# A two-block graph network on one core: where the last block's closing steps stand at the seam of the two attention layers

## Chip, core and metric

The kernel runs on one NeuronCore of a Trainium2 chip. The metric is device time in microseconds (us) of one execution. Step numbers v and unit numbers g below are the kernel's own. Times with a decimal point and four leading digits (1103.62) are positions in the profiled execution, counted from the start of its span.

## What is computed

The input is x (3327 x 256, float32) and a sparse 0/1 adjacency (3327 x 3327). A first block (a gated graph convolution with masked attention) gives x1. The second block, where the change lies, is two attention layers over h = relu(layernorm(x1)); its result is added to x1:

```python
def _gat_layer(x, W, adj):
    proj = x @ W
    Wh, Ws = jnp.split(proj, 2, axis=-1)
    scores = Wh @ Ws.T
    a = jax.nn.softmax(scores, axis=-1) * adj
    out = a @ Wh
    out = out + x
    return jax.nn.leaky_relu(out, NEG_SLOPE)
x = inputs
for l in range(W_stack.shape[0]):       # two layers
    x = _gat_layer(x, W_stack[l], adj)
```

## The kernel before, in words

Rows are padded to 26 tiles of 128. A block b is 256 query rows (13 blocks in a layer, 26 in both), a unit u is 256 key rows (13 units), and g = 13 b + u numbers the 338 score tiles of both layers. Every matrix product is done in three passes of float32r (high by high, high by low, low by high), so each operand is kept as a high part (written by ScalarE) and a low part (the difference, written by VectorE). A product group of 256 x 256 is 12 matmuls on TensorE.

Each engine has its own program, written out by hand as a loop over steps v; the engines meet only at semaphores. In a step, TensorE makes the scores of one unit (`scores`, recorded at L1104 in the helper `product3`) and the weighted sum of a unit 16 places earlier (`weigh`, L1302 to L1305). In between, VectorE keeps the running maximum, ScalarE copies the scores out, GpSimd subtracts the row maximum (L420), ScalarE takes the exponential (L594), VectorE masks and sums (L937, L947), ScalarE writes the high part (L600) and GpSimd the low part (L427).

A block closes so: `turn_sum` (TensorE, L1331) transposes the folded sums, `row_sum` (VectorE, L957 and L962) adds them and takes the reciprocal, `spread_rec` (ScalarE, L614) spreads it, `turn_sum_back` (TensorE, L1337) transposes it back, `keep_rec` (ScalarE, L620) copies it out, `weighted` (VectorE, L971) scales the accumulated sum into the tile Y, `residual` twice (VectorE, L977) adds the high and the low part of the layer's input, `leaky` (VectorE, L982) applies the slope, `x2_high` (ScalarE, L630) and `x2_low` (VectorE, L987) write the split result, for block 12 straight into XT in SBUF. Other blocks of layer one go through DRAM instead.

The two layers join at steps 181 to 188. The scores of unit 181 (the last unit of layer two's first block, b = 13) need x2 of block 12, the last one of layer one; its sum ends with `weigh(168)` at step LAST1 = 184. A gap of four steps (GAP) stands there, in which there are no other scores, and the Wh projections 13 to 25 of layer two (`project_wh`, L1104; high part `wh_high`, ScalarE L565; low part `wh_low`, VectorE L894) are laid into it by the table WH_AT:

```python
WH_AT |= {181: (13,), 182: (14,), 183: (15,), 184: (16, 17, 18, 19, 20, 21), 185: (22,), 186: (23, 24), 187: (25,)}
```

`project_wh(n)` for n from 17 on waits (L1258) until the low part of projection n - 2 is written; two PSUM banks take turns. At step 184 TensorE runs `turn_sum(12)`, `weigh(168)`, projections 16 to 21, and then `turn_sum_back(12)`. At step 185 it runs `scores(181)`, which waits for `x2_low` of block 12 (L1279), then projection 22; at step 186 `scores(182)`, `turn_max(13)` (L1313, waits for the folded maximum, L922), projection 23, `turn_max_back(13)` (L1319), projection 24. On ScalarE and VectorE each `wh_high(n)` and `wh_low(n)` of a step stands at the step's end; `keep_rec`, `weighted`, `residual`, `leaky`, `x2_high` and `x2_low` of block 12 stand in step 185, ahead of projection 22's parts. The maximum of unit 181 (L914, L915) and its fold (L922) stand in step 186, behind them. GpSimd's first subtraction of layer two (L420, g = 169) waits for the maximum of block 13 (`keep_max`, L610), and the exponential of g = 169 also for the low parts of all Wh projections (L593). SP loads the adjacency three units ahead (L312); it has no other transfer to issue in these steps.

Of the kernel before, what the change touches and what calls it, by code (L numbers as in the profile page):

```python
# [17 lines left out]
PAIRS = T // 2  # L18
# [52 lines left out]
def a_step(g):  # L71
    return g + LAG + GAP * (g >= CH)
# [5 lines left out]
LAST1 = a_step(CH - 1)  # L78

S_END = {s_step(UNITS * b + UNITS - 1): b for b in range(LAYERS * PAIRS)}  # L80
A_END = {a_step(UNITS * b + UNITS - 1): b for b in range(LAYERS * PAIRS)}

Q_AT = {s_step(UNITS * b + 9): b + 1 for b in range(LAYERS * PAIRS - 1)}
WH_AT = {13: (6, 7, 8), 14: (9, 10), 15: (11, 12)}
# [4 lines left out]
def two_graph_blocks(nc, xt, adjt, wx, rows, wst, out):  # L89
    ctx = ExitStack()  # L90
    with ctx:
# [185 lines left out]
        def wh_bank(n):  # L277
            u = n % UNITS
            if n < UNITS:
                return 4 + u % 2  # L280
            return 5 if u < 4 else 2 + u % 2
# [156 lines left out]
        def _(act):  # L438
# [121 lines left out]
            def wh_high(n):  # L560
                l, u = n // UNITS, n % UNITS
                act.wait_ge(wh_mm, n + 1)
                if l:
                    act.wait_ge(av_mm, CH - UNITS + u + 1)
                nc.scalar.activation(RA[:, 2 * u:2 * u + 2, 0:D],  # L565
                                     PS[:, wh_bank(n), :].rearrange("p (h c) -> p h c", h=2), ACT.Copy)\
                  .then_inc(wh_hi, 1)
# [20 lines left out]
            def exponent(g):  # L588
                act.wait_ge(sub_d, g + 1)
                if g >= 2:  # L590
                    act.wait_ge(sum_d, g - 1)
                if g == CH:
                    act.wait_ge(wh_lo, LAYERS * UNITS)  # L593
                nc.scalar.activation(PS[:, 2 + g % 2, :], RING[g % SLOTS], ACT.Exp).then_inc(exp_d, 1)  # L594

            def high(g):
                act.wait_ge(mask_d, g + 1)
                if g >= 3:
                    act.wait_ge(av_mm, g - 2)
                nc.scalar.activation(HI[g % 3], WA[g % 2], ACT.Copy).then_inc(hi_d, 1)  # L600
# [5 lines left out]
            def keep_max(b):  # L606
                act.wait_ge(t2_mm, b + 1)
                if b:
                    act.wait_ge(sub_d, UNITS * b)
                nc.scalar.activation(MB, PS[:, 6, 256:512], ACT.Copy).then_inc(mb_d, 1)  # L610
# [5 lines left out]
            def keep_rec(b):  # L616
                act.wait_ge(t4_mm, b + 1)
                if b:
                    act.wait_ge(y_d, b)
                nc.scalar.activation(RINB, PS[:, 7, 256:512], ACT.Copy).then_inc(rinb_d, 1)  # L620
# [66 lines left out]
            for v in range(STEPS):  # L687
                s, x, e = S_AT.get(v), A_AT.get(v + 1), S_AT.get(v - 1)
                if S_END.get(v - 2) is not None:
                    keep_max(S_END[v - 2])  # L690
                if A_END.get(v - 1) is not None:
                    keep_rec(A_END[v - 1])
                if x is not None:
                    exponent(x)
                if e is not None:
                    evict(e)
                if x is not None:
                    high(x)
                if S_END.get(v - 1) is not None:
                    spread_max(S_END[v - 1])  # L700
                if A_END.get(v) is not None:
                    spread_rec(A_END[v])
                if v in Q_AT:
                    q_high(Q_AT[v])
                if v == 154:
                    act.wait_ge(q_mm, PAIRS)
                    act.wait_ge(wh_mm, PAIRS)
                    nc.scalar.activation(WX[:, 0, :, D:2 * D], MS, ACT.Copy).then_inc(w_hi, 1)
                    nc.scalar.activation(WX[:, 0, :, 0:D], WRAW1[:, 1, :, 0:D], ACT.Copy).then_inc(w_hi, 1)
                b = A_END.get(v - 1 if v - 1 == LAST1 else v - 2)  # L710
                if b is not None and (b < PAIRS - 1 or v - 1 == LAST1 and b < PAIRS):
                    x2_high(b)
                for n in WH_AT.get(v, ()):
                    wh_high(n)
                if v == 2:
                    normalise1(PAIRS - 1)
                if v == X12_AT:
                    xt_high(PAIRS - 1)

        @block.vector  # L720
        def _(dve):
# [137 lines left out]
            for p in range(PAIRS):  # L859
# [18 lines left out]
                if p in LN_CHAIN:  # L878
                    i = LN_CHAIN[p]
# [10 lines left out]
            def wh_low(n):  # L890
                u = n % UNITS
                dve.wait_ge(wh_hi, n + 1)
                to = RA[:, 2 * u:2 * u + 2, :]
                nc.vector.tensor_tensor(to[:, :, D:2 * D], PS[:, wh_bank(n), :].rearrange("p (h c) -> p h c", h=2),  # L894
                                        to[:, :, 0:D].bitcast(F32), ALU.subtract).then_inc(wh_lo, 1)
# [156 lines left out]
            for v in range(STEPS):  # L1052
                x, e = A_AT.get(v + 1), S_AT.get(v - 1)
                if e is not None:
                    maximum(e)
                if S_END.get(v - 1) is not None:
                    fold_max(S_END[v - 1])
                if A_END.get(v - 1) is not None:
                    weighted(A_END[v - 1])
                if x is not None:  # L1060
                    mask(x)
                if A_END.get(v - 1) is not None:
                    residual(A_END[v - 1], 0)
                if x is not None:
                    total(x)
                if A_END.get(v - 1) is not None:
                    residual(A_END[v - 1], 1)
                if S_END.get(v - 1) is not None:
                    row_max(S_END[v - 1])
                if A_END.get(v + 1) is not None:  # L1070
                    fold_sum(A_END[v + 1])
                if A_END.get(v) is not None:
                    row_sum(A_END[v])
                b = A_END.get(v - 1 if v - 1 == LAST1 else v - 2)
                if b is not None and (v - 1 == LAST1 or b != PAIRS - 1):
                    leaky(b)
                if v in Q_AT:
                    q_low(Q_AT[v])
                if v == 154:
                    dve.wait_ge(w_hi, 4)  # L1080
                    nc.vector.tensor_tensor(WX[:, 1, :, D:2 * D], MS, WX[:, 0, :, D:2 * D].bitcast(F32),
                                            ALU.subtract).then_inc(wx_ready, 1)
                    nc.vector.tensor_tensor(WX[:, 1, :, 0:D], WRAW1[:, 1, :, 0:D], WX[:, 0, :, 0:D].bitcast(F32),
                                            ALU.subtract).then_inc(wx_ready, 1)
                b = A_END.get(v - 1 if v - 1 == LAST1 else v - 2)
                if b is not None and (b < PAIRS - 1 or v - 1 == LAST1 and b < PAIRS):
                    x2_low(b)
                for n in WH_AT.get(v, ()):
                    wh_low(n)
                if v == X12_AT:  # L1090
                    xt_low(PAIRS - 1)
                b = A_END.get(v - 3)
                if b is not None and b >= PAIRS:
                    result(b)

        @block.tensor
        def _(pe):
# [236 lines left out]
            def turn_sum_back(b):  # L1334
                pe.wait_ge(bcr_d, b + 1)
                for h in range(2):
                    last = nc.tensor.transpose(PS[:, 7, (2 + h) * P:(3 + h) * P], BCR[:, h, :], IDN[:, :])  # L1337
                last.then_inc(t4_mm, 1)
# [25 lines left out]
            for v in range(STEPS):  # L1364
                s, a = S_AT.get(v), A_AT.get(v)
                if v in Q_AT:
                    project_q(Q_AT[v])
                if v == X12_AT:
                    transpose_x(PAIRS - 1)
                if s is not None:  # L1370
                    scores(s)
                if S_END.get(v - 1) is not None:
                    turn_max(S_END[v - 1])
                if A_END.get(v) is not None:
                    turn_sum(A_END[v])
                b = A_END.get(v - 3)
                if b is not None and b >= PAIRS:
                    turn_out(b)
                if a is not None:
                    weigh(a)  # L1380
                if S_END.get(v - 1) is not None and not WH_AT.get(v):
                    turn_max_back(S_END[v - 1])
                for i, n in enumerate(WH_AT.get(v, ())):
                    project_wh(n)
                    if i == 0 and S_END.get(v - 1) is not None:
                        turn_max_back(S_END[v - 1])
                if A_END.get(v) is not None:
                    turn_sum_back(A_END[v])


# [34 lines left out]
```

## Time and profile before

| | |
|---|---|
| median of 3 runs | 1650.37 us (1650.23 to 1650.54) |
| the profiled execution's own time | 1650.44 us |
| its span (first to last instruction) | 1648.6 us |
| mean granted TensorE clock of the span | 0.993 |
| TensorE busy | 95% |
| VectorE busy | 72% |
| ScalarE busy | 66% |
| GpSimd busy | 60% |

The span is 1.84 us shorter than the execution's own time. In a timeline a row is: start (us from the span's start), duration (us), engine, source line, operation, written tile and read tiles, count, and in brackets the engine's idle time ahead of it with the instruction that ended it. Consecutive matmuls of one line are merged into one row; a matmul's modelled end lies after the start of the next, so the step from one group to the next is read from the starts. PE is TensorE, DVE is VectorE, ACT is ScalarE, POOL is GpSimd.

### The profile page before, as it was taken

The page shows a single profiled execution, that of the slowest core. Times are in us where ns is not written, and L with a number is a line of the kernel's source. Part 1 is how long each engine was busy: PE and PEld are TensorE (multiplying, and loading weights), DVE is VectorE, ACT ScalarE, POOL GpSimd, SP SyncE. Part 2 cuts the span into 40 slices and gives each one's busy share as a digit, 9 for nine tenths or more (in the row PEclk, how much of TensorE's full clock was granted, in tenths as well). Part 3 has the DMA queues.
Part 4 walks back from the last instruction along what each step waited for, and adds up shares of the span by engine and source line. Part 5 has one row for each costly group of instructions (what it writes and reads, how often), then busy time and mean ns, then how long its engine had stood idle before and what let it go on. Part 6 is the DMA issues. An engine that isn't in the chain of part 4 may idle for free.

```text
span 1648.6 us, 34734 instructions
## 1 busy us (share of the span) xinstructions
PE 1570.8 (95%) x12902; PEld 1544.9 (94%) x12902; DVE 1184.1 (72%) x2138; ACT 1086.5 (66%) x2115; POOL 996.7 (60%) x874
## 2 busy tenths in 40 slices
PE   5899999999999999999999999989999999999984
PEld 5899999999999999999999999979999999999984
DVE  6556766766675677777777778746777777777774
ACT  4679898989984566666666666636666666666653
POOL 1112222222210588888888888827888888888886
PEclk9999999999999999999999999999999999999998
DMA  4124444554430133333333335412333333333332
GB/s 144 39 52 116 121 118 117 135 133 117 122 85 26 56 97 97 96 96 97 97 96 97 98 96 207 136 32 81 100 97 96 101 100 97 102 97 97 97 103 71
DMA packets 88665, 163.35 MB, mean 99 GB/s; under 512 B 9265, under 2 KB 19376, under 8 KB 88240
## 3 DMA queue, kind: packets, MB, share of 16 engines
q1 hardware_dynamic: 60624, 113.41, 23.3%
q0 software_dynamic: 24336, 44.31, 11.0%
q10 hardware_dynamic: 3536, 3.41, 0.6%
q8 instruction: 102, 1.67, 0.4%
q14 instruction: 67, 0.55, 0.1%
HBM read 147.99 MB, written 13.11 MB: 98 GB/s over the span
## 4 chain that ended last, share of the span: by engine, by line
PE 74%; POOL 10%; issue 8%; DVE 3%; ACT 3%; DMA 0%; POOLq 0%; DVEq 0%; SPq 0%; ACTq 0%
PE PS L1104 26%; PE PS L1302 8%; PE PS L1305 7%; PE PS L1304 7%; POOL FR L427 5%; PE PS L1177 5%; PE PS L1174 5%; PE PS L1176 5%; PE PS L1175 5%; PE PS L1173 5%; POOL X L420 4%; DVE AF L937 1%; ACT FR L600 1%; ACT ROW L620 1%; POOL PAB L420 0%
## 5 line engine op out<-in xcount | busy, mean ns | idle before, releaser
L1104 PE MATMUL PS<-FR,RB 128*128 128x256 f32 x4056 | 541.3, 283 | 9.4 <-DVE RB L987 5.4
L427 POOL TENSOR_TENSOR FR<-AF,FR 128x512 fp32r<-128x512 f32 x338 | 449.7, 1330 | 162.9 <-ACT FR L600 162.9
L1104 PEld LDWEIGHTS PS<-FR,RB 128*128 128x128 f32 x4056 | 501.8, 189 | 18.1 <-ACT X L582 10.7
L420 POOL TENSOR_TENSOR X<-X,ROW 128x512 f32<-128x512 f32 x294 | 397.1, 1351 | 70.4 <-ACT ROW L610 70.4
L1302 PE MATMUL PS<-FR,RA 128*128 128x256 f32 x1352 | 389.0, 288 | 26.1 <-POOL FR L427 26.0
L1305 PE MATMUL PS<-FR,RA 128*128 128x256 f32 x1352 | 379.7, 281 | 0.0
L1304 PE MATMUL PS<-FR,RA 128*128 128x256 f32 x1352 | 378.9, 280 | 0.0
L1302 PEld LDWEIGHTS PS<-FR,RA 128*128 128x128 f32 x1352 | 254.3, 188 | 37.8 <-POOL FR L427 35.5
L937 DVE TENSOR_TENSOR AF<-PS,AJ 128x512 f32<-128x512 f32 x338 | 231.3, 684 | 79.5 <-ACT PS L594 78.5
L393 POOL DMA_DIRECT2D STGT<-adjt x169 | 90.3, 535 | 295.9 <-PE PS L1177 295.9
L582 ACT ACTIVATE X<-PS 128x512 f32<-128x512 f32 x271 | 161.1, 595 | 159.0 <-DVE AF L912 154.4
L600 ACT ACTIVATE FR<-AF 128x512 fp32r<-128x512 f32 x338 | 214.0, 633 | 74.1 <-DVE AF L937 72.3
L1304 PEld LDWEIGHTS PS<-FR,RA 128*128 128x128 f32 x1352 | 254.8, 188 | 0.0
L1305 PEld LDWEIGHTS PS<-FR,RA 128*128 128x128 f32 x1352 | 254.7, 188 | 0.0
L912 DVE TENSOR_TENSOR AF<-PS,AF 128x512 f32<-128x512 f32 x286 | 196.3, 687 | 74.9 <-PE PS L1104 71.9
L947 DVE TENSOR_TENSOR AF<-PS,AF 128x512 f32<-128x512 f32 x312 | 212.1, 680 | 0.0
L594 ACT ACTIVATE PS<-X 128x512 f32<-128x512 f32 x294 | 174.2, 593 | 50.9 <-POOL X L420 50.1
L1173 PE MATMUL PS<-RA,FR 128*128 128x258 f32 x676 | 192.1, 284 | 2.0 <-DVE FR L807 2.0
L1177 PE MATMUL PS<-RB,STGT 128*128 128x258 f32 x676 | 192.9, 285 | 0.0
L1174 PE MATMUL PS<-RA,FR 128*128 128x256 f32 x676 | 192.3, 284 | 0.0
L1176 PE MATMUL PS<-RB,STGT 128*128 128x258 f32 x676 | 192.2, 284 | 0.0
L1175 PE MATMUL PS<-RA,FR 128*128 128x258 f32 x676 | 191.3, 283 | 0.0
(138 smaller groups left out, 2378.0 us busy)
## 6 DMA issues: line engine op xcount, KB each, us to landing
AJ<-adjt SPq DMA_DIRECT2D x338, 256.0 KB, 2.7
STGT<-adjt POOLq DMA_DIRECT2D x169, 256.0 KB, 3.0
xt_scratch<-ROW SPq DMA_DIRECT2D x12, 512.0 KB, 2.6
RB<-xt_scratch SPq DMA_DIRECT2D x12, 512.0 KB, 4.9
x_scratch<-X ACTq DMA_DIRECT2D x13, 256.0 KB, 2.2
ROW<-x_scratch SPq DMA_DIRECT2D x13, 256.0 KB, 3.3
out<-ROW SPq DMA_DIRECT2D x12, 256.0 KB, 3.3
X<-xt SPq DMA_DIRECT2D x1, 1536.0 KB, 11.4
```

The source lines that it names most:

```text
L420: nc.gpsimd.tensor_tensor(slot, slot, MB.unsqueeze(1).broadcast_to([P, 2, 256]), ALU.subtract)\
L427: nc.gpsimd.tensor_tensor(LO[g % 2], WA[g % 2], HI[g % 3].bitcast(F32), ALU.subtract)\
L937: nc.vector.tensor_tensor(WA[g % 2], PS[:, 2 + g % 2, :], ADJ[g % NADJ], ALU.mult).then_inc(mask_d, 1)
L1104: last = nc.tensor.matmul(out, stationary(a, k), moving(b, k), start=(k == 0 and i == 0), stop=(k == K - 1 and i == 2))
L1173: nc.tensor.matmul(e_to[:, 0:GX], e_hi, RA[:, j, 0:GX], start=first, stop=False)
L1174: nc.tensor.matmul(e_to[:, 0:D], e_hi, RA[:, j, GX:GX + D], start=False, stop=False)
L1175: nc.tensor.matmul(e_to[:, 0:GX], e_lo, RA[:, j, 0:GX], start=False, stop=final)
L1176: nc.tensor.matmul(a_to[:, 0:GX], adj, G[:, j, 0:GX], start=first, stop=False)
L1177: last = nc.tensor.matmul(a_to[:, 0:GX], adj, G[:, j, GX:2 * GX], start=False, stop=final)
L1302: nc.tensor.matmul(to, w_hi_, hi, start=(u == 0 and h == 0 and d == 0), stop=False, skip_group_check=True)
L1304: nc.tensor.matmul(to, w_hi_, lo, start=False, stop=False, skip_group_check=True)
L1305: last = nc.tensor.matmul(to, w_lo_, hi, start=False, stop=final, skip_group_check=True)
```

## The change

`turn_sum_back(12)` moves on TensorE from behind projection 21 to behind projection 16. ScalarE does `keep_rec(12)` behind `wh_high(16)` and `x2_high(12)` behind `wh_high(18)`. VectorE does `weighted(12)` and the first `residual` behind `wh_low(16)`, the second `residual` and `leaky(12)` behind `wh_low(17)`, and `x2_low(12)` behind `wh_low(18)`. All of it is then in step 184; nothing else moves, no wait and no instruction is added or dropped.

```diff
 @block.scalar
-                if A_END.get(v - 1) is not None:
+                if A_END.get(v - 1) is not None and v - 1 != LAST1:
                     keep_rec(A_END[v - 1])
...
-                b = A_END.get(v - 1 if v - 1 == LAST1 else v - 2)
-                if b is not None and (b < PAIRS - 1 or v - 1 == LAST1 and b < PAIRS):
+                b = A_END.get(v - 2)
+                if b is not None and b < PAIRS - 1:
                     x2_high(b)
-                for n in WH_AT.get(v, ()):
+                for i, n in enumerate(WH_AT.get(v, ())):
                     wh_high(n)
+                    if v == LAST1 and i == 0:
+                        keep_rec(A_END[v])
+                    if v == LAST1 and i == 2:
+                        x2_high(A_END[v])
 @block.vector
-                if A_END.get(v - 1) is not None:
+                if A_END.get(v - 1) is not None and v - 1 != LAST1:
                     weighted(A_END[v - 1])
...
-                if A_END.get(v - 1) is not None:
+                if A_END.get(v - 1) is not None and v - 1 != LAST1:
                     residual(A_END[v - 1], 0)
...
-                if A_END.get(v - 1) is not None:
+                if A_END.get(v - 1) is not None and v - 1 != LAST1:
                     residual(A_END[v - 1], 1)
...
-                b = A_END.get(v - 1 if v - 1 == LAST1 else v - 2)
-                if b is not None and (v - 1 == LAST1 or b != PAIRS - 1):
+                b = A_END.get(v - 2)
+                if b is not None and b != PAIRS - 1:
                     leaky(b)
...
-                b = A_END.get(v - 1 if v - 1 == LAST1 else v - 2)
-                if b is not None and (b < PAIRS - 1 or v - 1 == LAST1 and b < PAIRS):
+                b = A_END.get(v - 2)
+                if b is not None and b < PAIRS - 1:
                     x2_low(b)
-                for n in WH_AT.get(v, ()):
+                for i, n in enumerate(WH_AT.get(v, ())):
                     wh_low(n)
+                    if v == LAST1 and i == 0:
+                        weighted(A_END[v])
+                        residual(A_END[v], 0)
+                    if v == LAST1 and i == 1:
+                        residual(A_END[v], 1)
+                        leaky(A_END[v])
+                    if v == LAST1 and i == 2:
+                        x2_low(A_END[v])
 @block.tensor
                     project_wh(n)
                     if i == 0 and S_END.get(v - 1) is not None:
                         turn_max_back(S_END[v - 1])
+                    if i == 0 and v == LAST1:
+                        turn_sum_back(A_END[v])
-                if A_END.get(v) is not None:
+                if A_END.get(v) is not None and v != LAST1:
                     turn_sum_back(A_END[v])
```

## Rows read from the trace of the kernel before

**Rows 1.** The page, section 4: the chain that ended last, shares by engine and line
```profile
PE 74%; POOL 10%; issue 8%; DVE 3%; ACT 3%; DMA 0%; POOLq 0%; DVEq 0%; SPq 0%; ACTq 0%
```

**Rows 2.** Waits, all engines, 1080 to 1125: who waited for whom, total, times, longest
```profile
POOL X L420 <- ACT ROW L610: 28.6, 1, 28.6
...
PE PS L1104 <- DVE RB L987: 5.4, 1, 5.4
```

**Rows 3.** Timeline of TensorE, 1084 to 1126
```profile
1088.62 9.34 PE L1104 MATMUL PS<-WX,RB 128*128 128x256 f32 x72
1097.79 0.38 PE L1337 MATMUL PS<-IDN,ROW 128*128 128x128 f32 x2
1103.62 2.90 PE L1104 MATMUL PS<-FR,RB 128*128 128x256 f32 x12 [5.45 <-DVE RB L987]
1106.32 2.27 PE L1104 MATMUL PS<-WX,RB 128*128 128x256 f32 x12
1108.43 1.57 PE L1104 MATMUL PS<-FR,RB 128*128 128x256 f32 x12
1111.19 0.44 PE L1313 MATMUL PS<-IDN,ROW 128*128 128x128 f32 x2 [1.19 <-DVE ROW L922]
1111.38 1.66 PE L1104 MATMUL PS<-WX,RB 128*128 128x256 f32 x12
...
1115.95 1.58 PE L1104 MATMUL PS<-WX,RB 128*128 128x256 f32 x12
1117.37 1.67 PE L1104 MATMUL PS<-FR,RB 128*128 128x256 f32 x12
```

**Rows 4.** Timeline of VectorE, 1088 to 1130
```profile
1090.86 0.69 DVE L894 TENSOR_TENSOR RA<-PS,RA 128x512 fp32r<-128x512 f32 x1 [2.13 <-ACT RA L565]
...
1098.62 0.69 DVE L894 TENSOR_TENSOR RA<-PS,RA 128x512 fp32r<-128x512 f32 x1 [0.74 <-ACT RA L565]
1099.23 0.68 DVE L971 TENSOR_TENSOR AF<-PS,ROW 128x512 f32<-128x512 f32 x1
1099.94 1.42 DVE L977 TENSOR_TENSOR AF<-AF,RB 128x512 f32<-128x512 f32 x2
1101.39 0.69 DVE L982 SCALAR_TENSOR_TENSOR AF<-AF 128x512 f32<-128x512 f32 x1
1102.78 0.69 DVE L987 TENSOR_TENSOR RB<-AF,RB 128x512 fp32r<-128x512 f32 x1 [0.69 <-ACT RB L630]
1109.26 0.69 DVE L894 TENSOR_TENSOR RA<-PS,RA 128x512 fp32r<-128x512 f32 x1 [5.79 <-ACT RA L565]
```

**Rows 5.** Timeline of ScalarE, 1088 to 1130
```profile
1088.77 0.42 ACT L614 ACTIVATE ROW<-COL 128x256 f32<-128x256 f32 x1 [1.29 <-DVE COL L962]
1090.23 0.60 ACT L565 ACTIVATE RA<-PS 128x512 fp32r<-128x512 f32 x1 [1.04 <-PE PS L1104]
1091.66 0.60 ACT L565 ACTIVATE RA<-PS 128x512 fp32r<-128x512 f32 x1 [0.83 <-PE PS L1104]
...
1098.48 0.38 ACT L620 ACTIVATE ROW<-PS 128x256 f32<-128x256 f32 x1
1102.12 0.63 ACT L630 ACTIVATE RB<-AF 128x512 fp32r<-128x512 f32 x1 [3.25 <-DVE AF L982]
1108.63 0.60 ACT L565 ACTIVATE RA<-PS 128x512 fp32r<-128x512 f32 x1 [5.88 <-PE PS L1104]
```

**Rows 6.** Windows: stretch, its length, busy us of each engine, granted clock, DMA
```profile
1088.60:1097.80 9.20, 9.05 (x75) 8.70 (x74) 3.51 (x6) 3.41 (x6) 0.00 (x0) 1.00 0.01 2
...
1103.60:1106.30 2.70, 2.68 (x12) 2.70 (x13) 0.00 (x0) 0.00 (x0) 0.00 (x0) 0.50 0.00 0
1106.30:1108.40 2.10, 2.10 (x14) 2.10 (x13) 0.00 (x0) 0.00 (x0) 0.00 (x0) 0.64 0.00 0
...
1111.20:1116.00 4.80, 4.80 (x41) 4.80 (x42) 1.75 (x4) 2.15 (x5) 0.32 (x1) 1.00 0.02 3
...
1180.00:1220.00 40.00, 39.78 (x336) 39.34 (x335) 31.68 (x51) 24.79 (x45) 33.62 (x27) 1.00 0.35 99
```

## The prediction

> **What bounds the kernel now.** I read the chain that ended last first: TensorE carries 74% of it [rows 1], so a stretch in which TensorE stands still is paid in full unless something else is late behind it. The windows of layer two show the same from near: in 1180 to 1220 TensorE is busy 39.78 of 40 us [rows 6]. Then the waits around the seam of the layers: TensorE waits once, 5.4 us, for the low part of block 12's result (L987) [rows 2]. Its next longest there is 1.19 us [rows 3]. GpSimd idles 28.6 us until the row maximum of block 13 is kept [rows 2], so it has nothing queued that a shorter wait could run into.
>
> The timelines show what the 5.4 us are made of. TensorE runs projections 16 to 21 from 1088.62, turns the reciprocal back at 1097.79 and then has only `scores(181)`, which starts at 1103.62 [rows 3]. Between these stands one chain, with no other work beside it: ScalarE keeps the reciprocal (1098.48), VectorE scales (1099.23), adds twice (1099.94), applies the slope (1101.39), ScalarE writes the high part (1102.12), VectorE the low one (1102.78, done 1103.47) [rows 4, 5]. Its input, the spread reciprocal, was ready at 1088.77 + 0.42 = 1089.19 [rows 5], nine microseconds before it was used.
>
> The idle time costs a second time. The 24 matmuls behind it run from 1103.62 to 1108.43, 4.81 us [rows 3], and the granted clock is 0.50 and then 0.64 there [rows 6]: the lower level, 1.2 GHz, and then a mix with 2.4 GHz. A group of 12 at full clock takes 1117.37 - 1115.95 = 1.42 us [rows 3]. So 4.81 - 2.84 = 1.97 us are lost to the clock after TensorE had stood for 5.45 us.
>
> **The change, part by part.** I walk the three engines through step 184 again, from the same start, with durations of these rows. Seven spacings are needed:
> - from a projection's start to the start of its `wh_high`: 1090.23 - 1088.62 = 1.61 us [rows 3, 5];
> - from there to `wh_low`: 1090.86 - 1090.23 = 0.63, and 0.69 for it [rows 4, 5];
> - from the end of `wh_low(n-2)` to the projection n that waits for it: the run of six took 1097.79 - 1088.62 = 9.17 us instead of 6 x 1.42 = 8.52 [rows 3]. The 0.65 over are two waits of 0.32 (projections 18 and 20), which puts the release at 0.22 us after the end;
> - VectorE operations that don't need each other follow at 0.61 us (1099.23 - 1098.62), dependent ones at 0.71 [rows 4];
> - leaky's end to `x2_high` 0.04, which takes 0.63, then 0.03 to `x2_low`, 0.69 [rows 4, 5];
> - the two transposes delay what is behind them by 1111.38 - 1111.19 = 0.19 us [rows 3];
> - ScalarE operations back to back save some 0.1 us each: 1098.48 starts before the one ahead of it has ended. I use that for `keep_rec` alone.
>
> Times below leave out the leading 10.
>
> TensorE: projection 16 from 88.62 to 90.04. The turn back finds the reciprocal ready since 89.19 (0.85 us of slack) and takes until 90.23. Projection 17 starts at 90.23 and its high part at 91.84.
>
> VectorE and ScalarE: `wh_low(16)` 90.86 to 91.55; `keep_rec` 90.7 to 91.1, under it; `weighted` 91.47 to 92.15; first `residual` 92.18 to 92.87; `wh_low(17)` 92.79 to 93.48, where it would have been free to start at 92.47; second `residual` 93.40; `leaky` 94.11 to 94.80; `wh_low(18)` 94.72 to 95.41; `x2_high` 94.84 to 95.47; `x2_low` 95.50 to 96.19; `wh_low(19)` 96.11 to 96.80, of which TensorE sees nothing.
>
> TensorE again, each projection held by its own group's end or by the low part two back: 18 at 91.77 (waits 0.12), 19 at 93.70 (waits 0.51, for `wh_low(17)` behind the two new operations), 20 at 95.63 (waits 0.51, for `wh_low(18)`), 21 at 97.05 (limit 97.02: just not held). So `scores(181)` can start at 98.47, and its input has been there since 96.19, 2.3 us early. The Wh run thus ends 98.47 - 97.79 = 0.68 us later than before, 0.19 of it the turn back, the rest the four VectorE operations between low parts.
>
> The gain of the first term is 1103.62 - 1098.47 = 5.15 us. No idle time longer than about half a microsecond is then ahead of `scores(181)`. Waits of 0.32 us stand already in the run with a granted clock of 1.00 over 9.2 us, and a wait of 1.19 at 1111.19 is followed by a clock of 1.00 [rows 3, 6]. So I take the clock as kept: the second term is the 1.97 us.
>
> **What is late next.** Projection 22 starts at 99.89, its high part at 101.50, its low part at 102.13 (1109.26 before [rows 4]). The maximum of unit 181 stands behind this low part in VectorE's order, so it and its fold, for which TensorE waits at 1111.19 [rows 3], move with the low part: 1109.26 - 1102.13 = 7.13 us, the sum of the two terms. TensorE idles there again, some 1.3 us in place of 1.19. From there on every engine meets the same order of work with the same distances: the kept maximum, GpSimd's restart, the first weighted sum. SP has only adjacency loads, each bound to the mask of an earlier unit, so they shift too. Nothing on GpSimd's or SP's queue is moved past. Block 12's result goes to SBUF, with no transfer. So I carry the 7.1 us to the end.
>
> Sum: 1650.44 - 5.15 - 1.97 = 1643.3 us for the profiled execution, whose span would be 1641.5. It stood 0.07 us above the median of the runs, which I neglect: 1643.3.
>
> **Bounds.** The moved operations' cost to TensorE doesn't stand in the trace. At best the three waits vanish (1.14 us): 1642.2. At worst each moved VectorE operation, and the wait for `x2_high`, is paid in full by the projections: 1103.47 - 1099.23 = 4.24 us in place of the 0.49 that I count [rows 4], or 3.75 more: 1647.1. I take my value since the rows give each start; it lies about a fifth of the way from the best end. The clock's term lies between 0 and 1.97 unless it falls where it was full.
>
> **Rivals.**
> - *The inserted work holds the Wh run.* VectorE is in order, so `x2_low` waiting for `x2_high` also holds `wh_low(19)`, and that TensorE. For it: the slack at projection 21 is 0.03 us. Against it: a slip of a few tenths costs only as much. Full price 1647.1; 7%.
> - *The clock isn't regained.* The idle time goes but the groups behind run at the lower level, from another cause than the 5.45 us. Against it: full clock after the 1.19 us [rows 6]. 1643.3 + 1.97 = 1645.3; 6%.
> - *Slower than before: the clock falls inside the Wh run.* Three short waits stand there instead of two, and longer, within 6 us, and then one of 1.3. If TensorE drops to the lower level at projection 19, each group costs 1103.62 to 1106.32 = 2.70 us instead of 1.42 [rows 3], 1.28 more; from the sixth such group on (7.12 / 1.28 = 5.6) the change loses. Nine groups give 1643.3 + 11.5 = 1654.8. Against it: 0.32 us waits with clock 1.00 [rows 6]. 3%. The Trainium skill, TensorE: Matmul & The Clock Gate, section A second HAM failure mode, states that short idles between matmul groups that cycle through PSUM banks can make the clock swing between its two levels. Row and rule differ for the waits seen so far; the longer ones decide.
> - *Nothing.* Something later (a load, GpSimd) sets the time, and the gain is given back: about 1650; 4%. Against it: GpSimd's 28.6 us of idle and TensorE's 99% in layer two [rows 2, 6].
>
> **How the numbers follow.** The forecast case has 80%, between 1642.2 and 1644.8. The first and second rival reach to 1647.1 and 1645.3. The range 1641.9 to 1645.8 takes in the best bound with 0.3 for the spread of the runs, the clock rival and the smaller part of the first rival. A measurement can tell 0.2%, 3.3 us: the limit is 1647.1. Faster 0.92, the same 0.05 (nothing, and the first rival's worst end), slower 0.03.
>
> **What would show it.** Right: TensorE's longest wait between 1088 and 1110 is about half a microsecond; `turn_sum_back` starts at 1090.04; `scores(181)` starts at 1098.5 with no idle before it and takes 1.42 us to the next group; granted clock 1.00 throughout; L1313 at 1104.1 with some 1.3 us idle; all later rows earlier by 7.1. Wrong: a wait on L987 that remains; projections 19 to 21 spaced by much over 1.9 us; a clock under 1.00 in 1093 to 1105; or a distance from L1313 to the span's end that isn't 1648.6 - 1111.19 = 537.4 us.

## The result, and the profile after

The changed kernel takes 1643.45 us (median of 6 runs, 1642.21 to 1643.69), the kernel before beside it 1649.9 us (6 runs, 1648.07 to 1650.54). The ratio is 0.9965, with a 95% interval of 0.9955 to 0.9974: faster by 4.3 to 7.4 us. The profiled execution took 1643.23 us, its span is 1641.4 us where that of before was 1648.6: 7.2 us less.

The page of the changed kernel, section 5, has the same group as before at the head of TensorE's matmuls, with its line number moved by 12. First before, then changed:

```profile
L1104 PE MATMUL PS<-FR,RB 128*128 128x256 f32 x4056 | 541.3, 283 | 9.4 <-DVE RB L987 5.4
```
```profile
L1116 PE MATMUL PS<-FR,RB 128*128 128x256 f32 x4056 | 539.9, 282 | 4.1 <-ACT X L582 1.8
```

Its idle time is 4.1 us instead of 9.4, and what ended most of it is no longer the split result. TensorE's waits in the changed kernel, 1080 to 1120 (who waited for whom, total, times, longest):

```profile
PE PS L1314 <- POOL FR L427: 1.5, 2, 0.9
PE PS L1325 <- DVE ROW L926: 1.2, 1, 1.2
PE PS L1116 <- ACT X L582: 1.2, 1, 1.2
PE PS L1116 <- DVE RA L898: 0.5, 2, 0.3
```

The 5.4 us of [rows 2] are gone. New are two waits of 0.3 us for low parts of Wh. Where TensorE was, timeline of the changed kernel:

```profile
1088.61 1.58 PE L1116 MATMUL PS<-WX,RB 128*128 128x256 f32 x12
1090.03 0.38 PE L1349 MATMUL PS<-IDN,ROW 128*128 128x128 f32 x2
1090.16 3.19 PE L1116 MATMUL PS<-WX,RB 128*128 128x256 f32 x24
1093.62 1.65 PE L1116 MATMUL PS<-WX,RB 128*128 128x256 f32 x12 [0.27 <-DVE RA L898]
1095.55 3.06 PE L1116 MATMUL PS<-WX,RB 128*128 128x256 f32 x24 [0.28 <-DVE RA L898]
1098.45 1.56 PE L1116 MATMUL PS<-FR,RB 128*128 128x256 f32 x12
1099.85 1.57 PE L1116 MATMUL PS<-WX,RB 128*128 128x256 f32 x12
1101.26 1.59 PE L1116 MATMUL PS<-FR,RB 128*128 128x256 f32 x12
1104.01 0.44 PE L1325 MATMUL PS<-IDN,ROW 128*128 128x128 f32 x2 [1.17 <-DVE ROW L926]
...
1112.99 1.68 PE L1116 MATMUL PS<-FR,RB 128*128 128x256 f32 x12 [1.15 <-ACT X L582]
1115.32 0.36 PE L1314 MATMUL PS<-FR,RA 128*128 128x256 f32 x1 [0.65 <-POOL FR L427]
```

Against [rows 3]: `scores(181)` starts at 1098.45 instead of 1103.62, with no idle time ahead of it. It and projection 22 together take 1101.26 - 1098.45 = 2.81 us instead of 4.81. `turn_max(13)` starts 7.18 us earlier behind the same wait. VectorE in between:

```profile
1090.86 0.69 DVE L898 TENSOR_TENSOR RA<-PS,RA 128x512 fp32r<-128x512 f32 x1 [2.13 <-ACT RA L565]
1091.47 0.68 DVE L975 TENSOR_TENSOR AF<-PS,ROW 128x512 f32<-128x512 f32 x1
1092.18 0.69 DVE L981 TENSOR_TENSOR AF<-AF,RB 128x512 f32<-128x512 f32 x1
1092.79 0.68 DVE L898 TENSOR_TENSOR RA<-PS,RA 128x512 fp32r<-128x512 f32 x1
1093.39 0.68 DVE L981 TENSOR_TENSOR AF<-AF,RB 128x512 f32<-128x512 f32 x1
1094.11 0.69 DVE L986 SCALAR_TENSOR_TENSOR AF<-AF 128x512 f32<-128x512 f32 x1
1094.72 0.68 DVE L898 TENSOR_TENSOR RA<-PS,RA 128x512 fp32r<-128x512 f32 x1
1095.50 0.69 DVE L991 TENSOR_TENSOR RB<-AF,RB 128x512 fp32r<-128x512 f32 x1
1096.11 0.68 DVE L898 TENSOR_TENSOR RA<-PS,RA 128x512 fp32r<-128x512 f32 x1
```

The chain that stood alone in [rows 4] is laced with three low parts (L898), with hardly a gap from 1090.86 to 1096.8. The split result is there at 1096.19, 2.3 us before TensorE reads it. Windows of the changed kernel (stretch, length, busy of each engine, granted clock), against [rows 6]:

```profile
1088.60:1098.50 9.90, 9.35 (x77) 8.96 (x76) 6.53 (x11) 4.20 (x8) 0.00 (x0) 1.00 0.01 2
...
1098.50:1101.30 2.80, 2.80 (x26) 2.80 (x26) 0.75 (x2) 0.60 (x1) 0.00 (x0) 1.00 0.00 0
```

The clock is full where it had been at 0.50 and 0.64.

### The profile page after: what moved, and what is told of

The parts are those of the page before. It is cut to its first block, busy times and chain, and to the rows that moved or that the text cites. A ratio compares the mean times of both kernels' runs of the same rounds, so it can differ in the third digit from the quotient of the medians.

```text
span 1641.4 us, 34734 instructions
## 1 busy us (share of the span) xinstructions
PE 1568.4 (96%) x12902; PEld 1542.8 (94%) x12902; DVE 1183.7 (72%) x2138; ACT 1086.6 (66%) x2115; POOL 996.9 (61%) x874
## 3 DMA queue, kind: packets, MB, share of 16 engines
q8 instruction: 102, 1.67, 0.4%
## 4 chain that ended last, share of the span: by engine, by line
PE 74%; POOL 11%; issue 8%; DVE 4%; ACT 3%; DMA 0%; POOLq 0%; DVEq 0%; SPq 0%; ACTq 0%
PE PS L1116 25%; PE PS L1314 7%; PE PS L1317 7%; PE PS L1316 7%; POOL FR L427 5%; PE PS L1189 5%; PE PS L1186 5%; PE PS L1188 5%; PE PS L1187 5%; PE PS L1185 5%; POOL X L420 5%; DVE AF L941 1%; ACT FR L600 1%; ACT ROW L620 1%; POOL PAB L420 0%
## 5 line engine op out<-in xcount | busy, mean ns | idle before, releaser
L427 POOL TENSOR_TENSOR FR<-AF,FR 128x512 fp32r<-128x512 f32 x338 | 449.8, 1331 | 162.7 <-ACT FR L600 162.7
```

The source lines that it names most:

```text
L427: nc.gpsimd.tensor_tensor(LO[g % 2], WA[g % 2], HI[g % 3].bitcast(F32), ALU.subtract)\
```

## The experiments

Executions differ by up to 3.6 us from each other (27 runs of the kernel before on one chip: 1647.23 to 1650.83), more than most of these experiments are about. So each is read at the seam: the distance from the start of `spread_rec(12)` (ScalarE, L614), which no edit moves, to the start of `scores(181)`, of `turn_max(13)` and of the first weighted sum of layer two (the row released by POOL L427 in the timelines). Each distance is a difference of two starts in one trace; the last column is the span less the start of that weighted sum.

| kernel | to `scores(181)` | to `turn_max(13)` | to first weighted sum | rest of the span |
|---|---|---|---|---|
| before | 14.85 | 22.42 | 33.73 | 526.1 |
| before, second trace | 14.87 | 22.34 | 33.65 | 526.2 |
| changed | 9.69 | 15.25 | 26.56 | 526.1 |
| changed, second trace | 9.72 | 15.30 | 26.61 | 526.2 |
| filled | 14.87 | 20.51 | 31.84 | 527.1 |
| turn back alone | 15.07 | 22.42 | 33.74 | 526.3 |
| split late | 11.97 | 19.17 | 30.48 | 526.2 |
| bunched | 10.94 | 16.51 | 27.82 | 526.2 |
| one each | 9.87 | 15.54 | 26.86 | 527.4 |
| early maximum | 9.73 | 13.97 | 25.26 | 526.9 |
| early maximum, second trace | 9.72 | 13.95 | 25.23 | 526.6 |
| projection 25 sooner | 9.68 | 13.92 | 24.89 | 526.6 |

**Is the clock's loss caused by the idle time?** The order of before, with work laid into the gap:

```diff
                 if A_END.get(v) is not None:
                     turn_sum_back(A_END[v])
+                if v == LAST1:
+                    pe.wait_ge(wh_lo, 17)
+                    for i in range(36):
+                        nc.tensor.matmul(PS[:, 5, 0:256], XT[:, 3, 0, i % 2, 0:P], WX[:, 0, i % 2, 0:D],
+                                         start=(i % 12 == 0), stop=(i % 12 == 11))
```

> The order of before, with 36 extra matmuls of 256 columns into PSUM bank 5 (read by nobody, overwritten later) behind turn_sum_back(12), to fill the idle time. Theory (the clock fell because TensorE stood for 5.45 us): the chain to L987 keeps its length, scores(181) starts at 1103.6 as before, but its group and the next take 1.42 us each with a granted clock of 1.00 instead of 2.70 and 2.11; the time is 1.97 us below before, some 1648.4 against 1650.4. Rival (those two groups are slow for another cause, such as reading XT just after it was written): the groups stay at 2.70 and 2.11, no change of the time.

Measured: 1647.88 us (11 runs), the kernel before 1648.93 (27 runs), ratio 0.9990 (0.9981 to 0.9999). TensorE in its timeline:

```profile
1097.04 4.45 PE L1392 MATMUL PS<-WX,RB 128*128 128x256 f32 x36
1102.74 1.64 PE L1104 MATMUL PS<-FR,RB 128*128 128x256 f32 x12 [1.25 <-DVE RB L987]
1104.22 1.57 PE L1104 MATMUL PS<-WX,RB 128*128 128x256 f32 x12
1105.63 1.59 PE L1104 MATMUL PS<-FR,RB 128*128 128x256 f32 x12
```

The chain is as long as before (14.87 against 14.85), but the two groups take 1105.63 - 1102.74 = 2.89 us instead of 4.81, with a granted clock of 1.00 in 1102.7 to 1105.6. The rival, slow for another cause, falls: the chain, its end and the two groups are as before, and only the idle time was cut. Against before, `turn_max(13)` comes 22.42 - 20.51 = 1.91 us sooner, and that is the clock's. The medians differ by less, 1.05 us, and the ratio's interval allows 0.2 to 3.1 us. In this trace the rest of the span is 1.0 us longer than that of before, and the granted clock is 0.91 in 1590 to 1610, where it is 1.00 before.

**Is the first hop worth anything by itself?** Of the change only the turn back and its copy:

```diff
+                if A_END.get(v - 1) is not None and v - 1 != LAST1:
                     keep_rec(A_END[v - 1])
...
+                    if v == LAST1 and i == 0:
+                        keep_rec(A_END[v])
...
+                    if i == 0 and v == LAST1:
+                        turn_sum_back(A_END[v])
```

> Of the change only the first hop: turn_sum_back(12) behind projection 16 and keep_rec(12) behind wh_high(16); VectorE's operations and the split stay in step 185. Theory (weighted is held by wh_low(21) in VectorE's order, not by the reciprocal): weighted still starts right behind wh_low(21), scores(181) within 0.1 us of 1103.6, idle time 5.4 to 5.6 us, time as before within 0.2 us. Rival (the hop through the two transposes and the copy is on the path): scores(181) 0.4 to 0.9 us earlier and the time lower by as much.

Measured: 1649.77 us, ratio 1.0004 (0.9995 to 1.0012). `scores(181)` comes 0.22 us later, not earlier, and the idle time is 5.66 us. The rival falls. The theory missed by 0.1 us: the transposes inside the run push the low parts a little. In this trace the granted clock was full again 3.7 us after `scores(181)` started (1106.45 - 1102.72) instead of 4.1 (1107.7 - 1103.62), and the two groups took 4.59 us instead of 4.81, so the distance to `turn_max(13)` is that of before.

**Does the split's place matter, and what does a shorter wait do to the clock?** The changed kernel with `x2_high` and `x2_low` at `i == 5` in place of `i == 2`.

> The changed kernel, but x2_high and x2_low of block 12 behind projection 21's parts instead of 18's. Theory: x2_low becomes 99.88 to 100.57 (behind wh_low(21)), scores(181) starts at 1100.7, 2.25 us later than in the changed kernel, and waits 2.2 us. If the clock survives such a wait the time is 1645.6, if it falls as behind the 5.45 us, up to 1647.6. Rival (the split has slack wherever it stands, the result of the seam is set elsewhere): 1643.4.

Measured: 1646.26 us (11 runs), ratio 0.9982 (0.9973 to 0.9991). TensorE in its timeline:

```profile
1100.38 2.60 PE L1116 MATMUL PS<-FR,RB 128*128 128x256 f32 x12 [2.10 <-DVE RB L991]
1102.77 2.21 PE L1116 MATMUL PS<-WX,RB 128*128 128x256 f32 x12
1104.82 1.59 PE L1116 MATMUL PS<-FR,RB 128*128 128x256 f32 x12
```

and its windows there:

```profile
1100.40:1100.70 0.30, 0.30 (x3) 0.30 (x4) 0.00 (x0) 0.00 (x0) 0.00 (x0) 1.00 0.00 0
1100.80:1104.10 3.30, 3.30 (x18) 3.30 (x17) 0.00 (x0) 0.00 (x0) 0.00 (x0) 0.50 0.00 0
```

The kernel before, for comparison:

```profile
1101.00:1103.60 2.60, 0.00 (x0) 0.01 (x1) 1.74 (x3) 0.63 (x1) 0.00 (x0) 0.50 0.00 0
1103.60:1107.70 4.10, 4.08 (x19) 4.10 (x20) 0.00 (x0) 0.00 (x0) 0.00 (x0) 0.50 0.00 0
```

`scores(181)` is 2.28 us later than in the changed kernel (2.25 expected), and the clock falls behind the wait: the two groups take 4.44 us instead of 2.81, 1.63 us lost. So a wait of 2.1 us cost 3.9 us at the seam, and nearly as much clock as one of 5.45 us. The windows show why: before, the clock was already low for the last 2.6 us of the idle time, and TensorE then worked 4.1 us at the lower level; here it fell just after TensorE had resumed, and TensorE worked 3.3 us at it. At 0.50 half of such a stretch is lost, which I estimate from these windows as 2.05 and 1.65 us. One execution of this version was traced; whether the clock fell in the other ten is open. The rival falls. This also shows how much of the gain hangs on the place: more than half of it (19.17 - 15.25 = 3.92 of 7.17 us) is gone with two operations standing three projections later.

**Does the order inside the run matter?** The changed kernel with all four operations on Y behind `wh_low(16)`:

```diff
                     if v == LAST1 and i == 0:
                         weighted(A_END[v])
                         residual(A_END[v], 0)
-                    if v == LAST1 and i == 1:
                         residual(A_END[v], 1)
                         leaky(A_END[v])
```

> The changed kernel, but all four operations on Y (weighted, residual, residual, leaky) behind wh_low(16). Theory (what the inserted work costs is the time that a low part stands behind it in VectorE's order): wh_low(17) starts at 1094.2 instead of 1092.8, projection 19 at 1095.1 instead of 1093.6, 20 at 1096.5, 21 at 1098.3, scores(181) at 1099.7, 1.2 us later than in the changed kernel: 1644.6. Rival (the projections have slack for it, the order inside the run doesn't matter): scores(181) at 1098.5, 1643.4.

Measured: 1644.04 us (5 runs), ratio 0.9968 (0.9955 to 0.9980); `scores(181)` 1.25 us later than in the changed kernel, 1.2 expected. The timeline shows where:

```profile
1094.13 4.81 PE L1115 MATMUL PS<-WX,RB 128*128 128x256 f32 x36 [1.74 <-DVE RA L898]
```

That is projection 19, held by `wh_low(17)` behind four operations in VectorE's order. The granted clock behind this wait of 1.74 us is 1.00:

```profile
1094.10:1096.50 2.40, 2.37 (x20) 2.40 (x21) 1.13 (x3) 0.60 (x1) 0.00 (x0) 1.00 0.02 7
```

So the inserted work is not free. It costs what a low part waits behind it, beyond the slack of its reader.

**Would a thinner spread be better?** The operations at `i` = 0, 1, 2, 3 and the split at 4.

> The changed kernel, but spread further: weighted behind wh_low(16), first residual behind 17, second behind 18, leaky behind 19, x2_high and x2_low behind projection 20's parts. Theory: with one 0.61 us operation for each projection the Wh run has its own pace again (projection 21 ends near 1098.0), but x2_low ends at 1098.5, so scores(181) starts at 1098.6, 0.1 to 0.2 us later than in the changed kernel: 1643.4 to 1643.6. Rival (the two waits of the changed kernel's Wh run are what is left to gain, x2 has slack): scores(181) at 1098.0, 0.5 us less.

Measured: 1641.4 us (5 runs), ratio 0.9953 (0.9939 to 0.9966). At the seam it is not better: `scores(181)` 0.18 us later than in the changed kernel, now waiting 0.45 us for the split:

```profile
1096.69 1.66 PE L1118 MATMUL PS<-FR,RB 128*128 128x256 f32 x12 [0.45 <-DVE RB L991]
```

The lower time must then lie outside the seam: `spread_rec(12)` itself starts at 1086.82 in this trace, 1.9 us earlier than in the changed kernel's, ahead of everything that was edited. Most of that is the clock near the start of the program. In both traces TensorE waits 1.96 us for VectorE and starts again at 114.17 (changed) and 113.66 (one each). Windows behind this wait, changed kernel first:

```profile
116.00:119.00 3.00, 3.00 (x19) 3.00 (x19) 1.99 (x3) 2.79 (x7) 0.37 (x1) 0.68 0.02 5
```
```profile
116.00:119.00 3.00, 3.00 (x27) 3.00 (x26) 2.45 (x4) 3.00 (x8) 0.53 (x1) 1.00 0.38 89
```

The lead of the thin spread's trace grows behind this wait from 0.51 us to 1.99 us: the same instruction of VectorE (L820) starts at 309.59 and 307.60. The rival falls, since the split has no slack here.

**Is the next wait an order too?** The changed kernel with the maximum of unit 181 and its fold ahead of `wh_low(22)`:

```diff
+                if v == SEAM + GAP:
+                    maximum(S_AT[v])
+                    fold_max(S_END[v])
                 for i, n in enumerate(WH_AT.get(v, ())):
                     wh_low(n)
```

(and left out of step 186).

> The changed kernel, with the maximum of unit 181 and its fold ahead of wh_low(22) in VectorE's order instead of behind it. Theory (the wait of 1.17 us at turn_max(13) is VectorE's order, not the work): the fold ends by 1101.4, TensorE doesn't wait at turn_max, which starts at 1102.7 instead of 1104.0, and all behind it moves by 1.3 us: 1642.1. Rival (the first weighted sum of layer two is set by the last Wh projection's parts, or by GpSimd, and the wait comes up again there): the wait at turn_max goes, one of the later waits grows by up to 1.3 us, 1643.4.

Measured: 1640.43 us (5 runs), ratio 0.9953 (0.9940 to 0.9965). TensorE in its timeline:

```profile
1099.87 1.58 PE L1119 MATMUL PS<-FR,RB 128*128 128x256 f32 x12
1101.29 0.38 PE L1328 MATMUL PS<-IDN,ROW 128*128 128x128 f32 x2
...
1110.24 1.68 PE L1119 MATMUL PS<-FR,RB 128*128 128x256 f32 x12 [1.14 <-ACT X L582]
1112.58 0.36 PE L1317 MATMUL PS<-FR,RA 128*128 128x256 f32 x1 [0.66 <-POOL FR L427]
```

The wait at `turn_max(13)` is gone and the first weighted sum comes 1.30 us sooner. The two later waits are as they were, 1.14 and 0.66, so nothing is given back there. The rest of the span is 0.8 us longer than the changed kernel's, by a low clock near its end that a second trace of the same version doesn't have. First this trace, then the second:

```profile
1590.60:1593.80 3.20, 3.20 (x16) 2.97 (x15) 0.75 (x2) 1.29 (x3) 2.88 (x3) 0.50 0.24 76
```
```profile
1590.60:1593.80 3.20, 2.52 (x22) 2.31 (x20) 1.61 (x3) 1.56 (x4) 2.87 (x3) 1.00 0.23 74
```

The waits ahead of it are alike: 0.76, 0.20, 0.87 and 0.69 us in the first, 0.77, 0.19, 0.88 and 0.69 in the second. The second's rest of the span is 0.4 us longer than the changed kernel's: there the clock is at 0.50 when TensorE makes its last four transposes, which take 1.11 us instead of 0.66.

**Repeats beside each other, on one chip.**

> The kernel before once more, with its trace, so that the distance from the high part of projection 16 to turn_max(13) can be read in a second execution. Theory (the two slow groups are a steady cost of the idle time): 20.8 to 21.1 us, as 20.96 in the first trace; differences between executions lie elsewhere in the program. Rival (the clock comes back at another point in each execution): the idle time stays 5.4 us, the two groups together take another time than 4.81 us, by 0.3 us or more.

> The changed kernel once more, beside the others on one chip. Both theories: the distance from the high part of projection 16 to turn_max(13) is 13.7 to 13.9 us, as 13.78 in its first trace. If differences between executions lie outside the seam, the distance from turn_max(13) to the end of the span is between 537 and 539 us again, and the start of projection 16's high part between 1088 and 1091. Time 5.5 to 7.5 us below before's.

> The changed kernel with the maximum of unit 181 and its fold ahead of wh_low(22), now beside the changed kernel itself. Theory: distance 12.5 us instead of 13.8, time 1.3 us below the changed kernel's. Rival (given back later): distance 12.5 but a later wait of TensorE in layer two longer by 1.3 us.

Measured: before 1649.12 us (15 runs; 11 more of its copy 1648.35), changed 1642.29 us (5 runs, ratio 0.9961, 0.9949 to 0.9974), early maximum 1641.6 us (0.9957, 0.9944 to 0.9969). In the second trace of before the idle time is 5.45 us again and the two slow groups take 4.71 us instead of 4.81, so the rival (0.3 us or more) falls. The seam distances repeat within 0.1 us, and those from the high part of projection 16 to `turn_max(13)` are 20.86, 13.84 and 12.48 us, as expected. Early maximum is 1.38 us shorter than the changed kernel at the seam, 0.7 us in the medians, whose intervals overlap: the seam tells the two apart, the runs don't.

**And the wait behind that?** Early maximum with projection 25 a step sooner: `186: (23, 24, 25)` in WH_AT.

> early_max with projection 25 in step 186 instead of 187. In early_max the exponential of unit 169 waits 0.84 us for the low part of projection 25. Theory (what follows is bound by a bundle of chains): keep_max(13) now stands behind the high part of projection 25, 1.5 us later, GpSimd starts 1.5 us later, the exponential comes 0.3 us earlier at most, and TensorE's waits of 1.14 and 0.66 us move without shrinking: time as early_max within 0.4 us. Rival (the last low part alone holds the exponential): the first weighted sum 1.4 us earlier, time 1.4 us below early_max.

Measured: 1641.1 us (5 runs), ratio 0.9951 (0.9937 to 0.9964). ScalarE in its timeline:

```profile
1106.74 0.60 ACT L565 ACTIVATE RA<-PS 128x512 fp32r<-128x512 f32 x1 [0.92 <-PE PS L1119]
1107.24 0.38 ACT L610 ACTIVATE ROW<-PS 128x256 f32<-128x256 f32 x1
1108.69 0.60 ACT L582 ACTIVATE X<-PS 128x512 f32<-128x512 f32 x1 [1.08 <-DVE AF L914]
1109.19 0.60 ACT L594 ACTIVATE PS<-X 128x512 f32<-128x512 f32 x1
```

The kept maximum (L610) now stands behind the high part of projection 25, and GpSimd starts 1.45 us later, as the theory had it (both measured from `spread_rec(12)`), and still the first weighted sum is 0.37 us earlier than in early maximum. TensorE's two waits there sum to 1.46 us instead of 1.80: they did shrink by those 0.3 us, which the theory had put down as no shrinking. The rival's 1.4 us did not come. This is the shortest of the versions by its seam, 1.67 us ahead of the changed kernel's.

## Why the prediction came out

*The bound and the idle time.* That the chain from `weighted` to `x2_low` had nothing beside it and its input was ready nine microseconds early was right. The first term, 5.15 us, measured 1103.62 - 1098.45 = 5.17.

*The Wh run.* `scores(181)` was put at 1098.47 and starts at 1098.45. The parts are a little off, and their errors cancel. The turn back delays by 1090.16 - 1090.03 = 0.13 us, not 0.19. A projection follows its low part's end by 1093.62 - 1093.47 = 0.15 us, not 0.22. The last two groups take 1098.45 - 1095.55 = 2.90 us, not 2.84. The waits for `wh_low(17)` and `wh_low(18)` fall where they were put, at projections 19 and 20 (1093.62 and 1095.55, put at 1093.70 and 1095.63), but show as 0.27 and 0.28 us of idle, as a group's modelled end lies after the next one's earliest start. That the inserted work is paid through VectorE's order, and how much, is shown by the bunched and the thin spread: +1.25 and +0.18 us at `scores(181)`, where the same walk through the rows gave 1.2 and 0.1 to 0.2.

*The clock.* The second term, 1.97 us, measured 4.81 - 2.81 = 2.00, and the filled kernel shows its cause with the order untouched. The clock stayed at 1.00 over the short waits, so the rival in which it falls inside the Wh run did not happen. Here some luck may be in it, as the danger was nearer than the rival's argument made it. The prediction leaned on 0.32 and 1.19 us and said nothing of what lies between that and 5.45; a wait of 2.1 us did lower the clock, and in the first trace of early maximum it fell near the end of the program with no wait over 0.87 us in the 7 us ahead of it. Both traces of the changed kernel have 1.00 at the seam; its other executions weren't traced. The rule of the Trainium skill beside it (TensorE: Matmul & The Clock Gate, section A second HAM failure mode) is not borne out at the seam, where the granted clock is 1.00 behind waits of 0.3 to 1.7 us between groups. The drop in early maximum, behind short waits between groups, is of the kind that it states.

*What is late next.* The wait at `turn_max(13)` was put at 1.3 us and is 1.17, as before, and its start at 1104.1 is 1104.01. From it to the end of the span it is 1641.4 - 1104.01 = 537.4 us, to the tenth as before: nothing was given back.

*The sum.* 1643.3 against a median of 1643.45, but this closeness has some luck in it. The terms were taken from one execution of 1650.44 us, and the prediction neglected how executions differ. More runs of the kernel before lie from 1647.23 to 1650.83, so that one was among its longer. By the medians of the same comparison the gain is 6.45 us, by the ratio 4.3 to 7.4, by the traces 7.2 (7.0 in the second pair). The difference lies outside the seam. In the traces the seam repeats within 0.1 us, while its start moves by 1.9 us (1086.82 to 1088.77) and the rest of the span behind it between 526.1 and 527.4 us. The two executions that the prediction and the result are read from happen to agree in both: 1088.77 and 1088.76, 526.1 and 526.1. In part the differences are the clock's again: the drop at 114 us, absent in one each, and drops at the end of the program, as in early maximum and in one each (granted clock 0.73 in 1590 to 1600, rest 527.4 us). Before the drop at 114 us the traces are already up to 1.5 us apart (TensorE starts again behind its wait at 112.69 to 114.21); for that the cause stays open.

## What to carry to other kernels

When an in-order engine idles for a chain whose input has long been ready, look for work already in its queue and lace the chain into it, a piece behind each producer: the price is then how long each producer's own consumer waits behind the piece, and it can be worked out from starts and durations of one trace before anything is built. Bunching the same pieces, or leaving only the last one late, gave back 1.25 and 3.9 of some 7 us. Price an idle stretch of TensorE together with the clock of the groups behind it, as a loss that a shorter wait can bring too, and for effects of one or two microseconds compare distances between fixed instructions of the traces, not the runs' times.

## What the runs showed of the hardware

What a wait at the seam did to TensorE's granted clock: 1.00 behind idle times of 1.17, 1.25 and 1.74 us, a fall to 0.50 just behind one of 2.10 us, 0.50 already within those of 5.45 and 5.66 us. I had not expected the 2.10 us wait to cost nearly as much (1.63 us over two groups) as one more than twice as long (2.00 us).

These lengths are no threshold. The same wait of 1.95 to 1.98 us, at 112 to 114 us, stands in all twelve traces; in eleven the granted clock fell to 0.50 at its end or behind it, and in one each it stayed at 1.00. At 1590 us it fell in one trace of early maximum and not in the other, behind the same waits of at most 0.88 us. So a full clock behind a wait in one execution doesn't promise it in the next, and such drops are part of why executions of one kernel differ by a microsecond or two. At the seam, the drop by itself, without a longer wait, is worth 1.91 us: that is what 36 matmuls whose result nobody reads bought back.
